# Handing one group in nine of the transposed probabilities to GpSimd in a four-layer attention stack on eight cores

## The chip, the cores and the metric

The kernel runs on all 8 cores of one Trainium2 chip. Four cores share one batch element; layers that work over all rows are computed by each core in full, and the last attention is shared out by rows. The metric is the device time in microseconds (us) of the slowest core, and a comparison is between medians of several runs. TensorE is called PE below, VectorE DVE, ScalarE ACT, GpSimd POOL and SyncE SP.

## What is computed

Four residual layers on x (2 x 1024 x 256): an attention with cosine similarity and a learned position bias (L0), a mixture of experts (L1), an attention with a given bias of 16 x 1024 x 1024 (L2), and a second attention with cosine similarity (L3). Each attention has 16 heads of 64, one shared key and value head, a causal mask, and one extra "null" key whose probability and value are added. Cut to one of the two that matter here:

```python
sim = einsum('bhid,bjd->bhij', q, k) + attn_bias        # 16 heads, 1024 x 1024, causal
attn = softmax(concat([null, sim]), axis=-1)
out = einsum('bhij,bjd->bhid', attn, v) + null_weight * null_value
x = x + layernorm(out @ Wout) * g_out
```

## The kernel before

The work goes layer by layer. An attention layer is a projection, `attend` (lines 1359 to 1671) and `merge` (from line 1674). The stage `attend` in L0 is called L0a here and in L2 it is called L2a; both work over all 1024 rows, so both use the plan `FULL`. L3a, the third use of `attend`, has `own=True`, two row blocks and its own plan.

**Tiles and groups.** The rows are 8 blocks of 128. Row block r has r+1 key tiles of 128 x 128, so a head has `TRI` = 36 tiles and `GROUPS` = 9 groups of four. The tiles are taken in the row order of the plan, and a group may hold tiles of two or three row blocks.

**One head, engine by engine.** PE makes the scores of a row block by two products per key tile (lines 1502 and 1506; L2a adds one 128-column product per row block for the mask, line 1505). DVE adds the bias and finds the minimum with one instruction per row block (`add`, line 1567). ACT takes the exponential with one instruction per row block and a read of the sums (`exps`, line 1605). PE transposes each 128 x 128 tile of float32 probabilities into one of three PSUM banks `t_ps` (`turn`, line 1518). A transposed group of 128 x 512 is then split into two 16-bit halves: ACT copies it to `pT_hi` (line 1614), DVE subtracts that from the float32 value in PSUM and writes `pT_lo` (line 1576). PE multiplies four tiles of both halves with the values, three products of 64 columns per tile, twelve per group (`weigh`, lines 1534 to 1536). The halves live in a ring of `RING` = 6 slots.

**The end of a head.** ACT takes the exponential of the null logits (`nexp`, line 1621) and copies the summed output out of PSUM (`o_sb`, line 1624). POOL subtracts for the null logits (`nprob`, line 1645, semaphore `null_diff`, which ACT's `nexp` waits for), adds the denominators (`den`, line 1653), and after DVE's reciprocal (line 1583) it runs the five instructions of `divide` (lines 1459 to 1469) that write the head's part of `O`. For heads 3 to 10 POOL also makes one 128 x 256 piece of `Wout_lo` (line 1670). The last head's `divide` runs on DVE.

**What sets the order.** Nothing is dynamic: each engine's stream is written out by loops over spots. PE's spots are the 36 tiles of each head, and DVE's and ACT's are the 9 groups. `Plan` says how many spots ahead of its first tile each row block's scores, bias add and exponential are placed, and `sums_read` and `inverted` say that the end of head u-1 is placed at group 1 of head u on ACT and DVE. PE runs `weigh` of group g behind `turn` of group g+2 (`LAG` = 2). POOL's stream for head u is `subtract(u)`, `denominators(u)`, `divide(u)`, `Wout_lo`. On the path between the engines:

```python
if j == 0:
    wait(pe, lo_ready, count(u, GROUPS, g + 1 - TURNS))       # line 1517: a bank is free
...
wait(pe, lo_ready, count(u, GROUPS, g + 1))                   # line 1527: weigh needs the low half
...
wait(a, null_diff, count(u, 1, 1))                            # ACT, finish(u), before nexp
```

Of the kernel before, what the change touches and what calls it, by code (L numbers as in the profile page):

```python
# [186 lines left out]
class Plan:  # L187
# [8 lines left out]
    inverted: int  # L196


FULL = Plan(order=(3, 4, 1, 6, 2, 7, 0, 5), bank=(0, 1, 3, 1, 3, 1, 0, 2), score=(12, 20, 17, 14, 11, 10, 10, 28),
            add=(15, 16, 26, 12, 14, 11, 13, 13), exp=(24, 7, 26, 7, 7, 4, 9, 6), sums_read=1, inverted=1)  # L200
OWN_ROWS = Plan(order=(0, 1), bank=(0, 1), score=(14, 14), add=(16, 12), exp=(8, 4), sums_read=1, inverted=1)


# [1155 lines left out]
def attend(nc, keep, tag, cosine, bias, bias_sb, bias_in, qT_dram, first_q, q_stored, split, load_next, own=False):  # L1359
# [44 lines left out]
    rden = [sb(f"rden{n}", [P, RQ]) for n in range(2)]  # L1404
    rback = [sb(f"rback{n}", [P, RQ]) for n in range(2)]
    back_ready = sem("back_ready")
    nw = [sb(f"nw{n}", [P, RQ]) for n in range(2)]
    o_null = sb("o_null", [P, RQ, DH])
    o_sb = [sb(f"o_sb{n}", [P, RQ, DH]) for n in range(2)]
# [30 lines left out]
        return count(u, RQ, p + 1 - back)  # L1440

    LAG = 2

    def g_slot(u, g):

# [2 lines left out]
    def count(u, n, c=0):  # L1448

        return u * n + c  # L1450
# [20 lines left out]
    with nc.Block() as block:  # L1471
# [16 lines left out]
        @block.tensor  # L1488
        def _(pe):
            def scores(u, p):  # L1490

                b, r = u % 2, order[p]
                if p == 0:

                    wait(pe, q_in[b], u // 2 * 32)
                wait(pe, row_added, rows_until_free(u, p))
                n = key_tiles[r] * P
                out = score_tile(p)
                keys = S - n if cosine else 0
                for c in range(0, n, ONE_BANK):  # L1500
                    w = min(ONE_BANK, n - c)
                    pe.matmul(out[:, c:c + w], q1[b][:, r * P:(r + 1) * P],  # L1502
                              K1[:, keys + c:keys + c + w], start=True, stop=False)
                    if not cosine and c + w == n:
                        pe.matmul(out[:, n - P:n], keep["ident_mask"][:, :], keep["later16"][:, :], start=False, stop=False)
                    last = pe.matmul(out[:, c:c + w], q2[b][:, r * P:(r + 1) * P],  # L1506
                                     K2[:, keys + c:keys + c + w], start=False, stop=True)
                last.then_inc(scored, 1)

            def turn(u, i):  # L1510

                if i in start:
                    wait(pe, exp_done, count(u, RQ, start.index(i) + 1))
                g, j = divmod(i, 4)
                bank = (GROUPS * u + g) % TURNS
                if j == 0:
                    wait(pe, lo_ready, count(u, GROUPS, g + 1 - TURNS))
                last = pe.transpose(t_ps[bank][:, j * P:(j + 1) * P], prob[u % 2][:, i * P:(i + 1) * P], ident[:, :])  # L1518
                if j == 3:
                    last.then_inc(turned, 1)  # L1520

            def weigh(u, g):

                slot = g_slot(u, g)
                if g == 0:
                    wait(pe, o_taken, count(u, 1, 1 - SUMS))
                wait(pe, lo_ready, count(u, GROUPS, g + 1))
                for j in range(4):
                    r, c = tiles[4 * g + j]
                    key_tile = NT - key_tiles[r] + c if cosine else c  # L1530
                    sums = o_ps[u % SUMS][:, r, :]
                    hi, lo = pT_hi[slot][:, j * P:(j + 1) * P], pT_lo[slot][:, j * P:(j + 1) * P]
                    v_hi, v_lo = V[:, key_tile, 0:DH], V[:, key_tile, DH:2 * DH]
                    pe.matmul(sums, hi, v_hi, start=c == 0, stop=False)  # L1534
                    pe.matmul(sums, hi, v_lo, start=False, stop=False)  # L1535
                    last = pe.matmul(sums, lo, v_hi, start=False, stop=c == key_tiles[r] - 1)  # L1536
                last.then_inc(pv_done, 1)

            for spot in range(H * TRI):
                for u, p in scored_before.get(spot, ()):  # L1540
                    scores(u, p)
                turn(*divmod(spot, TRI))
                late = (spot + 1) // 4 - 1 - LAG
                if (spot + 1) % 4 == 0 and late >= 0:
                    weigh(*divmod(late, GROUPS))
            for g in range(GROUPS - LAG, GROUPS):
                weigh(H - 1, g)

        @block.vector
        def _(v):  # L1550
            def add(u, p):

                par, buf, r = u % 2, u % 2, order[p]
                n = key_tiles[r] * P
                at = start[p] * P
                if p == 0:
                    if cosine:
                        wait(v, bias_in[buf][0], (u // 2 + 1) * 16)
                    wait(v, turned, count(u, GROUPS, -GROUPS))
                    wait(v, null_diff, count(u, 1, -1))  # L1560
                if not cosine:
                    wait(v, bias_in[buf][p], (u // 2 + 1) * 16)
                wait(v, scored, count(u, RQ, p + 1))
                tri = r * (r + 1) // 2 * P
                src = bias_sb[buf][:, 0:n] if cosine else bias_sb[buf][:, tri:tri + n]

                v.tensor_tensor_reduce(out=prob[par][:, at:at + n], in0=score_tile(p), in1=src,  # L1567
                                       scale=unscale, scalar=NS[:, u, r:r + 1], op0=ALU.add,
                                       op1=ALU.min, accum_out=ext[par][:, r:r + 1]).then_inc(row_added, 1)

            def split(u, g):

                slot, bank = g_slot(u, g), (GROUPS * u + g) % TURNS
                wait(v, hi_ready, count(u, GROUPS, g + 1))
                wait(v, pv_done, count(u, GROUPS, g + 1 - RING))
                v.scalar_tensor_tensor(out=pT_lo[slot][:, :], in0=t_ps[bank][:, :], scalar=P_SCALE,  # L1576
                                       in1=pT_hi[slot][:, :], op0=ALU.mult, op1=ALU.subtract).then_inc(lo_ready, 1)

            def finish(u):

                par = u % 2
                wait(v, den_ready, count(u, 1, 1))
                v.reciprocal(rden[par][:, :], den[par][:, :]).then_inc(rden_ready, 1)

            for spot in range(H * GROUPS):
                for u, p in added_before.get(spot, ()):
                    add(u, p)
                u, g = divmod(spot, GROUPS)
                split(u, g)
                if g == plan.inverted and u > 0:  # L1590
                    finish(u - 1)
            finish(H - 1)
            divide(v, H - 1)

        @block.scalar
        def _(a):
# [12 lines left out]
            def split(u, g):  # L1609

                slot, bank = g_slot(u, g), (GROUPS * u + g) % TURNS
                wait(a, turned, count(u, GROUPS, g + 1))
                wait(a, pv_done, count(u, GROUPS, g + 1 - RING))
                a.activation(pT_hi[slot][:, :], t_ps[bank][:, :], ACT.Copy, scale=P_SCALE).then_inc(hi_ready, 1)  # L1614

            def finish(u):

# [20 lines left out]
        @block.gpsimd  # L1638
        def _(pool):
            def subtract(u):  # L1640

                par = u % 2
                wait(pool, row_added, count(u, RQ, RQ))
                wait(pool, null_exp, count(u, 1, -1))
                pool.tensor_tensor(nprob[par][:, :], ext[par][:, :], NS[:, u, 0:RQ], ALU.subtract).then_inc(null_diff, 1)

            def denominators(u):

                par = u % 2
                wait(pool, null_exp, count(u, 1, 1))  # L1650
                wait(pool, exp_done, count(u, RQ, RQ))
                wait(pool, rden_ready, count(u, 1, -1))
                pool.tensor_tensor(den[par][:, :], rsum[u % 3][:, :], nexp[par][:, :], ALU.add).then_inc(den_ready, 1)

            queries_stored(pool)
            if own:
                subtract(0)
            for u in range(H):
                if not own:
                    subtract(u)  # L1660
                elif u + 1 < H:
                    subtract(u + 1)
                denominators(u)
                if u < H - 1:
                    divide(pool, u)

                if 0 <= u - SPLIT_OUT < W_TILES:
                    j = u - SPLIT_OUT
                    pool.wait_ge(w_hi, 1)
                    pool.tensor_tensor(W_lo[:, j, :], W[:, j, :], W_hi[:, j, :].bitcast(F32), ALU.subtract).then_inc(w_lo, 1)  # L1670
# [666 lines left out]
```

## Time and profile before

| what | value |
|---|---|
| median of 3 runs (lowest, highest) | 905.11 us (903.89, 906.14) |
| the profiled execution, its own time | 904.32 us |
| its span, slowest core (5) | 902.5 us |
| spans of the eight cores | 893.3 to 902.5 us |
| L0a, from 133 to 327 us: PE, DVE, ACT, POOL busy | 187.74, 187.38, 184.39, 66.50 us of 194 |
| L2a, from 527 to 723 us: PE, DVE, ACT, POOL busy | 190.23, 188.89, 184.68, 66.54 us of 196 |

The profile is of one execution, on the slowest of its cores. Times inside it are counted from the start of that core's span. PE's matmuls are pipelined and their ends are modelled, so a busy PE says little of how close PE is to its limit; the distance between the starts of two instructions says more. On DVE and ACT, too, an instruction starts before the one ahead of it has ended, so sums are made from distances between starts.

### The profile page before, as it was taken

The numbers are of one execution on the slowest core, as the hardware profiler recorded it, in microseconds if no ns is written. First come the engines' busy times: TensorE is split into PE (matmuls) and PEld (weight loads), VectorE is DVE, ScalarE is ACT, GpSimd is POOL, SyncE is SP. The second block draws the span as 40 slices with busy tenths as digits, with TensorE's granted clock in tenths as the row PEclk, the third lists the DMA queues.
The fourth block names the chain that finished last, engine by engine and source line by source line (L and its number), as shares of the span: only waits on it lengthen the run. The fifth ranks groups of instructions, "written<-read, shape, count | busy, mean of one in ns | idle before, by whom it ended". The sixth has DMA issues, their size and how long they took to land. (4 is left out here: it accounts for less than half of the span.)

```text
span 902.5 us, 21793 instructions; the slowest of 8 cores (893.3 to 902.5 us)
## 1 busy us (share of the span) xinstructions
PE 787.9 (87%) x8084; PEld 610.1 (68%) x8084; DVE 722.6 (80%) x1594; ACT 586.8 (65%) x1276; POOL 251.3 (28%) x443
## 2 busy tenths in 40 slices
PE   5768849999999979689996989999999897767985
PEld 2325437788888879478874468788888786445765
DVE  7846869999999969466694469999999968567973
ACT  2436769999999955121103269999999832557982
POOL 0900001233333324270001003333333335002640
PEclk9979979999999999799998989999999999868997
DMA  5020334356223100200003848667777020144730
GB/s 131 0 55 1 92 95 112 96 142 168 86 84 84 42 2 1 59 0 1 1 1 111 212 135 280 225 238 247 247 233 236 25 57 1 46 110 139 161 82 12
DMA packets 75817, 91.43 MB, mean 101 GB/s; under 512 B 31620, under 2 KB 53024, under 8 KB 75712
## 3 DMA queue, kind: packets, MB, share of 16 engines
q1 hardware_dynamic: 74672, 89.00, 33.9%
q8 instruction: 64, 1.05, 0.5%
q10 hardware_dynamic: 1040, 1.05, 0.4%
q14 instruction: 41, 0.34, 0.1%
HBM read 79.89 MB, written 9.35 MB: 99 GB/s over the span
## 5 line engine op out<-in xcount | busy, mean ns | idle before, releaser
L1567 DVE CUSTOM_DVE_ANT_0 L2a_prob<-L2a_s_ps,L_bias,NS 128x512 f32<-128x512 f32 (+7 forms) x128 | 101.4, 811 | 5.5 <-PE L2a_s_ps L1506 3.7
L1567 DVE CUSTOM_DVE_ANT_0 L0a_prob<-L0a_s_ps,L_bias,NS 128x512 f32<-128x512 f32 (+7 forms) x128 | 101.5, 812 | 4.2 <-PE L0a_s_ps L1506 4.2
L1605 ACT ACTIVATE L2a_prob<-L2a_prob,L2a_ext 128x512 f32<-128x512 f32 (+7 forms) x128 | 98.7, 773 | 6.2 <-DVE L2a_ext L1567 6.1
L1518 PE MATMUL L0a_t_ps<-ident,L0a_prob 128*128 128x128 f32 x576 | 101.2, 281 | 0.5 <-ACT L0a_prob L1605 0.5
L1605 ACT ACTIVATE L0a_prob<-L0a_prob,L0a_ext 128x512 f32<-128x512 f32 (+7 forms) x128 | 98.7, 773 | 4.0 <-DVE L0a_ext L1567 3.8
L1518 PE MATMUL L2a_t_ps<-ident,L2a_prob 128*128 128x128 f32 x576 | 100.4, 280 | 0.5 <-ACT L2a_prob L1605 0.5
L1576 DVE SCALAR_TENSOR_TENSOR L0a_pT_lo<-L0a_t_ps,L0a_pT_hi 128x512 f16<-128x512 f32 x144 | 94.8, 685 | 2.9 <-ACT L0a_pT_hi L1614 2.7
L1576 DVE SCALAR_TENSOR_TENSOR L2a_pT_lo<-L2a_t_ps,L2a_pT_hi 128x512 f16<-128x512 f32 x144 | 94.7, 684 | 2.8 <-ACT L2a_pT_hi L1614 2.7
L1614 ACT ACTIVATE L2a_pT_hi<-L2a_t_ps 128x512 f16<-128x512 f32 x144 | 83.3, 590 | 1.5 <-PE L2a_t_ps L1518 0.2
L1614 ACT ACTIVATE L0a_pT_hi<-L0a_t_ps 128x512 f16<-128x512 f32 x144 | 82.0, 588 | 2.2 <-PE L0a_t_ps L1518 1.4
L1518 PEld LDWEIGHTS L0a_t_ps<-ident,L0a_prob 128*128 128x128 f32 x576 | 65.6, 142 | 5.9 <-ACT L0a_prob L1605 1.0
L1534 PE MATMUL L0a_o_ps<-V,L0a_pT_hi 128*128 128x64 f16 x576 | 65.7, 193 | 2.2 <-ACT L0a_o_sb L1624 0.7
L1534 PE MATMUL L2a_o_ps<-V,L2a_pT_hi 128*128 128x64 f16 x576 | 65.7, 193 | 1.5 <-ACT L2a_o_sb L1624 0.7
L1518 PEld LDWEIGHTS L2a_t_ps<-ident,L2a_prob 128*128 128x128 f32 x576 | 64.8, 141 | 1.6 <-ACT L2a_prob L1605 1.2
L1536 PE MATMUL L0a_o_ps<-V,L0a_pT_lo 128*128 128x64 f16 x576 | 65.6, 193 | 0.0
L1535 PE MATMUL L0a_o_ps<-V,L0a_pT_hi 128*128 128x64 f16 x576 | 65.6, 193 | 0.0
L1535 PE MATMUL L2a_o_ps<-V,L2a_pT_hi 128*128 128x64 f16 x576 | 65.6, 193 | 0.0
L1536 PE MATMUL L2a_o_ps<-V,L2a_pT_lo 128*128 128x64 f16 x576 | 65.6, 193 | 0.0
L1502 PE MATMUL L0a_s_ps<-K,L_first_q 128*128 128x512 f16 x192 | 62.2, 333 | 2.9 <-PEq L105 2.2
L1502 PE MATMUL L2a_s_ps<-K,L_first_q 128*128 128x512 f16 x192 | 62.5, 330 | 2.4 <-PEq L105 1.6
L1506 PE MATMUL L2a_s_ps<-K,L_first_q 128*128 128x512 f16 x192 | 62.5, 330 | 0.0
L1506 PE MATMUL L0a_s_ps<-K,L_first_q 128*128 128x512 f16 x192 | 61.2, 332 | 0.0
(487 smaller groups left out, 2394.4 us busy)
## 6 DMA issues: line engine op xcount, KB each, us to landing
L_bias<-table SPq DMA_DIRECT2D x32, 512.0 KB, 4.7
L_bias<-in_fside_16xSxS SPq DMA_DIRECT2D x16, 512.0 KB, 6.7
L_first_q<-qT SPq DMA_DIRECT2D x28, 256.0 KB, 3.1
L_bias<-in_fside_16xSxS SPq DMA_DIRECT2D x16, 448.0 KB, 5.6
L_bias<-in_fside_16xSxS SPq DMA_DIRECT2D x16, 384.0 KB, 6.8
qT<-O SPq DMA_DIRECT2D x10, 512.0 KB, 3.8
L_bias<-in_fside_16xSxS SPq DMA_DIRECT2D x16, 320.0 KB, 4.6
L_bias<-in_fside_16xSxS SPq DMA_DIRECT2D x16, 256.0 KB, 4.0
```

The costliest lines, as they stand in the source:

```text
L1502: pe.matmul(out[:, c:c + w], q1[b][:, r * P:(r + 1) * P], K1[:, keys + c:keys + c + w], start=True, stop=False)
L1506: last = pe.matmul(out[:, c:c + w], q2[b][:, r * P:(r + 1) * P], K2[:, keys + c:keys + c + w], start=False, stop=True)
L1518: last = pe.transpose(t_ps[bank][:, j * P:(j + 1) * P], prob[u % 2][:, i * P:(i + 1) * P], ident[:, :])
L1534: pe.matmul(sums, hi, v_hi, start=c == 0, stop=False)
L1535: pe.matmul(sums, hi, v_lo, start=False, stop=False)
L1536: last = pe.matmul(sums, lo, v_hi, start=False, stop=c == key_tiles[r] - 1)
L1567: v.tensor_tensor_reduce(out=prob[par][:, at:at + n], in0=score_tile(p), in1=src, scale=unscale, scalar=NS[:, u, r:r + 1], op0=ALU.add, op ...
L1576: v.scalar_tensor_tensor(out=pT_lo[slot][:, :], in0=t_ps[bank][:, :], scalar=P_SCALE, in1=pT_hi[slot][:, :], op0=ALU.mult, op1=ALU.subtrac ...
L1605: a.activation(prob[par][:, at:at + n], prob[par][:, at:at + n], ACT.Exp, bias=ext[par][:, r:r + 1], scale=-1.0, accum_out=rsum[u % 3][:, ...
L1614: a.activation(pT_hi[slot][:, :], t_ps[bank][:, :], ACT.Copy, scale=P_SCALE).then_inc(hi_ready, 1)
```

## The change

One set, `ON_POOL = {5}` (empty for L3a), names the groups whose halves are made by POOL. For group 5 of each head ACT no longer writes `pT_hi` but a float32 copy of the transposed group in SBUF (`pT`, one buffer). DVE skips the group. POOL copies `pT` to `pT_hi` in 16 bits, waits for that, and subtracts it from `pT` into `pT_lo`. Two new semaphores count POOL's halves; PE's `weigh` waits for the one or the other, and PE's `turn` may use a bank of a POOL group again as soon as ACT has copied it. In POOL's stream the two instructions of head u+1 stand between `denominators(u)` and `divide(u)`. The plan `FULL` has another row order (row blocks 5 and 6 change places), other score banks and other spots.

```diff
-FULL = Plan(order=(3, 4, 1, 6, 2, 7, 0, 5), bank=(0, 1, 3, 1, 3, 1, 0, 2), score=(12, 20, 17, 14, 11, 10, 10, 28),
-            add=(15, 16, 26, 12, 14, 11, 13, 13), exp=(24, 7, 26, 7, 7, 4, 9, 6), sums_read=1, inverted=1)
+FULL = Plan(order=(3, 4, 1, 5, 2, 7, 0, 6), bank=(3, 0, 2, 0, 0, 2, 3, 0), score=(11, 18, 22, 15, 12, 11, 9, 18),
+            add=(14, 23, 24, 14, 17, 11, 10, 22), exp=(18, 5, 17, 6, 8, 2, 6, 3), sums_read=1, inverted=1)
+    pT = sb("pT", [P, ONE_BANK])
+    ON_POOL = {5}
+    if own:
+        ON_POOL = set()
+    def wait_low(eng, n):
+        whole, g = divmod(n, GROUPS)
+        if n < 0:
+            return
+        if g in ON_POOL:
+            eng.wait_ge(lo_ready_pool, whole * len(ON_POOL) + sum(i <= g for i in ON_POOL))
+        else:
+            eng.wait_ge(lo_ready, whole * (GROUPS - len(ON_POOL)) + g + 1 - sum(i < g for i in ON_POOL))
+    def wait_free(eng, n):
+        if n >= 0 and n % GROUPS in ON_POOL:
+            eng.wait_ge(hi_ready, n + 1)
+        else:
+            wait_low(eng, n)
...
 # PE, turn and weigh
-                    wait(pe, lo_ready, count(u, GROUPS, g + 1 - TURNS))
+                    wait_free(pe, count(u, GROUPS, g - TURNS))
-                wait(pe, lo_ready, count(u, GROUPS, g + 1))
+                wait_low(pe, count(u, GROUPS, g))
...
 # DVE, split
+                if g in ON_POOL:
+                    return
...
 # ACT, split
+                if g in ON_POOL:
+                    wait(a, lo_ready_pool, u * len(ON_POOL) + sum(i < g for i in ON_POOL))
+                    a.activation(pT[:, :], t_ps[bank][:, :], ACT.Copy, scale=P_SCALE).then_inc(hi_ready, 1)
+                else:
+                    a.activation(pT_hi[slot][:, :], t_ps[bank][:, :], ACT.Copy, scale=P_SCALE).then_inc(hi_ready, 1)
...
 # POOL
+            def split(u, g):
+                slot, n = g_slot(u, g), u * len(ON_POOL) + sum(i < g for i in ON_POOL)
+                wait(pool, hi_ready, count(u, GROUPS, g + 1))
+                wait(pool, pv_done, count(u, GROUPS, g + 1 - RING))
+                pool.tensor_copy(pT_hi[slot][:, :], pT[:, :]).then_inc(hi_ready_pool, 1)
+                wait(pool, hi_ready_pool, n + 1)
+                pool.tensor_tensor(pT_lo[slot][:, :], pT[:, :], pT_hi[slot][:, :], ALU.subtract).then_inc(lo_ready_pool, 1)
...
                     subtract(u + 1)
+                if u == 0:
+                    low_halves(0)
                 denominators(u)
+                if u + 1 < H:
+                    low_halves(u + 1)
                 if u < H - 1:
                     divide(pool, u)
```

## Rows read from the trace of the kernel before

**Rows 1.** Stages inside L0a and L2a: width, each engine's busy us (instructions), PE's granted clock
```profile
210.00:230.00 20.00, 19.90 (x290) 16.17 (x288) 20.00 (x47) 19.52 (x48) 9.46 (x16) 1.00 0.59 154
640.00:660.00 20.00, 20.00 (x298) 16.65 (x297) 19.80 (x47) 19.30 (x47) 9.44 (x16) 1.00 0.73 218
```

**Rows 2.** Line L1621, once a head: count, durations, first and last start
```profile
L1621 ACT ACTIVATE L0a_nexp<-L0a_nprob x12: 193/195/198, 188.6 to 315.4; 128x8 f32<-128x8 f32 x12
L1621 ACT ACTIVATE L2a_nexp<-L2a_nprob x6: 202/206/207, 604.8 to 663.5; 128x8 f32<-128x8 f32 x6
```

**Rows 3.** Timeline of DVE in L0a: start us, length us, instruction; a low half and what follows
```profile
275.10 0.69 DVE L1576 SCALAR_TENSOR_TENSOR L0a_pT_lo<-L0a_t_ps,L0a_pT_hi 128x512 f16<-128x512 f32 x1
275.70 0.88 DVE L1567 CUSTOM_DVE_ANT_0 L0a_prob<-L0a_s_ps,L_bias,NS 128x640 f32<-128x640 f32 x1
```

**Rows 4.** Timeline of PE in L0a: a weigh, scores, turns behind them, turns behind a weigh
```profile
275.07 0.19 PE L1534 MATMUL L0a_o_ps<-V,L0a_pT_hi 128*128 128x64 f16 x1
...
275.42 0.27 PE L1502 MATMUL L0a_s_ps<-K,L_first_q 128*128 128x256 f16 x1
...
275.64 0.60 PE L1518 MATMUL L0a_t_ps<-ident,L0a_prob 128*128 128x128 f32 x4
...
278.09 0.63 PE L1518 MATMUL L0a_t_ps<-ident,L0a_prob 128*128 128x128 f32 x4
278.56 0.19 PE L1534 MATMUL L0a_o_ps<-V,L0a_pT_hi 128*128 128x64 f16 x1
```

**Rows 5.** Timeline at the end of L0a: four turns, and the ACT copy waiting for them
```profile
321.91 0.64 PE L1518 MATMUL L0a_t_ps<-ident,L0a_prob 128*128 128x128 f32 x4
...
322.58 0.60 ACT L1614 ACTIVATE L0a_pT_hi<-L0a_t_ps 128x512 f16<-128x512 f32 x1 [0.22 <-PE L0a_t_ps L1518]
```

**Rows 6.** Groups of POOL instructions: form, count, busy us, mean ns, idle before
```profile
L163 POOL TENSOR_SCALAR Wq<-Wq,gcol 128x1024 f32<-128x1024 f32 x6 | 17.4, 2904 | 0.0
...
L693 POOL MEMSET L_first_q<- 64x2048 f16 x2 | 3.6, 1802 | 51.1 <-DVE K L747 51.1
...
L323 POOL TENSOR_SCALAR_AFFINE_SELECT ident<-ident 128x128 f32<-128x128 f32 x1 | 0.3, 292 | 0.2 <-POOL ident L321 0.2
```

**Rows 7.** Timeline of POOL for one head of L0a that has a piece of Wout_lo
```profile
269.55 0.20 POOL L1653 TENSOR_TENSOR L0a_den<-L0a_rsum,L0a_nexp 128x8 f32<-128x8 f32 x1 [6.06 <-ACT L0a_nexp L1621]
270.36 0.21 POOL L1459 TENSOR_TENSOR L0a_nw<-L0a_nexp,L0a_rden 128x8 f32<-128x8 f32 x1 [0.60 <-DVE L0a_rden L1583]
...
271.68 1.05 POOL L1466 TENSOR_TENSOR L0a_o_sb<-L0a_o_sb,L0a_rback 128x512 f32<-128x512 f32 x1
272.87 1.30 POOL L1469 TENSOR_TENSOR O<-L0a_o_sb,L0a_o_null 128x512 f32<-128x512 f32 x1
274.12 0.74 POOL L1670 TENSOR_TENSOR Wout_lo<-Wout,Wout_hi 128x256 fp32r<-128x256 f32 x1
274.80 0.22 POOL L1645 TENSOR_TENSOR L0a_nprob<-L0a_ext,NS 128x8 f32<-128x8 f32 x1
```

**Rows 8.** Timeline of ACT in the same head, from nexp to behind group 5
```profile
269.28 0.20 ACT L1621 ACTIVATE L0a_nexp<-L0a_nprob 128x8 f32<-128x8 f32 x1
...
270.45 1.24 ACT L1614 ACTIVATE L0a_pT_hi<-L0a_t_ps 128x512 f16<-128x512 f32 x2
...
273.59 0.59 ACT L1614 ACTIVATE L0a_pT_hi<-L0a_t_ps 128x512 f16<-128x512 f32 x1
274.07 0.94 ACT L1605 ACTIVATE L0a_prob<-L0a_prob,L0a_ext 128x768 f32<-128x768 f32 x1
```

**Rows 9.** Ends of L0a and L2a: last two nexp starts; L0a's last write, merge's first turn
```profile
L1621 ACT ACTIVATE L0a_nexp<-L0a_nprob x2: 198/199/200, 315.4 to 323.1; 128x8 f32<-128x8 f32 x2
L1621 ACT ACTIVATE L2a_nexp<-L2a_nprob x2: 201/203/205, 710.9 to 718.7; 128x8 f32<-128x8 f32 x2
325.94 0.69 DVE L1469 TENSOR_TENSOR O<-L0a_o_sb,L0a_o_null 128x512 f32<-128x512 f32 x1
327.46 3.41 PE L1753 MATMUL L0m_t_ps<-ident,O 128*128 128x128 f32 x16 [2.98 <-PEq L105]
```

More of the change, by code:

```diff
@@ L1406, in attend @@
     back_ready = sem("back_ready")
+    lo_ready_pool, hi_ready_pool = sem("lo_ready_pool"), sem("hi_ready_pool")
+    pT = sb("pT", [P, ONE_BANK])
     nw = [sb(f"nw{n}", [P, RQ]) for n in range(2)]
@@ L1613, in split @@
                 wait(a, pv_done, count(u, GROUPS, g + 1 - RING))
-                a.activation(pT_hi[slot][:, :], t_ps[bank][:, :], ACT.Copy, scale=P_SCALE).then_inc(hi_ready, 1)
+                if g in ON_POOL:
[3 more added lines that the diff above has]
+                    a.activation(pT_hi[slot][:, :], t_ps[bank][:, :], ACT.Copy, scale=P_SCALE).then_inc(hi_ready, 1)
             def finish(u):
@@ L1645, in subtract, with low_halves @@
                 pool.tensor_tensor(nprob[par][:, :], ext[par][:, :], NS[:, u, 0:RQ], ALU.subtract).then_inc(null_diff, 1)
+            def split(u, g):
[5 more added lines that the diff above has]
+                pool.tensor_tensor(pT_lo[slot][:, :], pT[:, :], pT_hi[slot][:, :], ALU.subtract).then_inc(lo_ready_pool, 1)
+            def low_halves(u):
+                for g in sorted(ON_POOL):
+                    split(u, g)
             def denominators(u):
```

## The prediction, made before the changed kernel was run

> **What bounds the kernel now.** I read the page first: the span is nearly the sum of its stages, and the change touches two of them, L0a and L2a. Then I read the busy time by stages [rows 1]. In L0a DVE is busy for all of 20 us, ACT for 19.52, PE for 19.90. In L2a PE is busy for all of it and DVE for 19.80. Three engines are near their limit together, so what one gives up is worth only the distance to the next. POOL is at 9.5 of 20. Next, the pace: `nexp` comes once a head, so its starts give the period [rows 2]. L0a: (315.4 - 188.6)/11 = 11.53 us. L2a: (663.5 - 604.8)/5 = 11.74.
>
> Then each engine's own need per head, from distances between starts. **DVE** in L0a never idles, so its need is the period, 11.53; one low half takes 0.60 of it (275.10 to 275.70) [rows 3]. **PE**: a weigh holds it 0.35 us (275.07 to 275.42). Two score products of 256 columns take 0.22, so one of 128 columns takes 0.055. Four turns take 0.47 behind a weigh (278.09 to 278.56) and 0.03 less behind scores, 0.44 (four last 0.60 there, 0.63 here) [rows 4]. Placing the old score spots in PE's stream, the scores stand straight behind a weigh twice a head (spots 24 and 28), so seven groups pay 0.47. PE in L0a: 72 score products x 0.055 = 3.96, turns 7 x 0.47 + 2 x 0.44 = 4.17, weighs 9 x 0.35 = 3.15, sum 11.28. L2a adds eight mask products, 0.44: 11.72. So L2a, at 11.74, already runs at PE's own pace, and L0a stands only 0.25 above it. **ACT** is at most 19.52/20 x 11.53 = 11.25.
>
> **The change, part by part.**
>
> *DVE loses one low half of nine.* L0a's DVE need falls to 10.93. It binds no more; PE is next.
>
> *PE keeps all its work.* In the new plan only spot 32 has scores straight behind a weigh, so eight turns pay 0.47: 11.31 in L0a, 11.75 in L2a. The most that the steady part can give is 0.22 a head in L0a and nothing in L2a.
>
> *ACT writes a float32 copy instead of a 16-bit one.* Its exponentials already write float32: 768 elements in 0.94, so 512 in at most 0.63, beside 0.59 for the 16-bit copy [rows 8]. Costed at nothing, at most 0.04 a head: ACT's need stays under PE's, which is its cover; without that it would add the 0.04. Its new wait, for the one buffer `pT`, is for POOL's halves a head ago and long met.
>
> *POOL's two instructions.* The subtraction has two full operands, as the write of `O`: 1.30 us. It could be 1.05, as with one operand repeated [rows 7], or as much above, 1.55, if the 16-bit operand costs extra (an estimate). No wide one-operand copy stands in the trace. An upper bound is the one-operand TENSOR_SCALAR: 2.904 for 1024 elements, with 0.2 for a small instruction [rows 6, 7] 1.54 for 512. A lower one is the MEMSET, a quarter of 1.802: 0.45. The nearest is the affine select, which reads one operand and writes one: (0.292 - 0.20)/120 = 0.77 ns an element, so 0.20 + 504 x 0.00077 = 0.59. I take 0.60. The Trainium skill (GPSIMD Engine Reference, section 4.1, Engine selection) says that one-operand elementwise work on GpSimd goes at roughly line rate. At one element a cycle of the 1.2 GHz in that page's section 1 that is, as an estimate, 0.43 plus the start; my sum would stay as it is, and the TENSOR_SCALAR row, also of one operand, speaks against it: with it the sum is the second rival's.
>
> POOL follows ACT by some 0.08 (`nexp` ends at 269.48, `den` starts at 269.55) [rows 7, 8] and its own instruction by 0.14 (272.73 to 272.87) [rows 7]. From ACT's copy to the low half: 0.08 + 0.60 + 0.14 + 1.30 = 2.12 us, where DVE needed 0.68.
>
> *PE's weigh of group 5 now waits for that.* Queued behind it on PE are the turns of group 8 and all that follows. ACT's copy starts 0.31 after the last of four turns has started (321.91 + 0.47 - 0.11 = 322.27, and 322.58) [rows 4, 5]; then 0.60 of copy, 2.12, and 0.08 for PE to follow: 3.11 us. Meanwhile PE has the rest of that turn 0.11, weigh 3, turn 6, the scores of the next head's row blocks 3, 4 and 1 (11 tiles, 1.21), weigh 4 and turn 7: 0.11 + 0.35 + 0.47 + 1.21 + 0.35 + 0.47 = 2.96, in L2a 3.12. So PE waits 0.15 a head in L0a and nothing in L2a. L0a: 11.46.
>
> *POOL's stream is moved.* `divide(u)` and `Wout_lo` now stand behind the halves of head u+1, which wait for ACT's copy of group 5; behind `divide(u)` stands `subtract(u+1)`, and ACT's `nexp(u+1)` waits for that, with ACT's next exponentials queued behind. The loop from `nexp` to `nexp`: ACT to the end of group 5's copy, 269.28 to 274.18 = 4.90, of which 0.17 is a wait (two copies 0.65 apart where one is followed after 0.48) [rows 8], so 4.73; halves 2.12; `nw` to `nprob` 270.36 to 274.80 = 4.44, without `Wout_lo` 3.76; `nprob` 0.22; ACT follows 0.08. Sum 10.91, and 11.59 in the eight heads with `Wout_lo`. In those, L0a goes at 11.59, 0.06 over now; L2a's 11.75 covers it.
>
> Steady part: L0a 7 x (11.46 - 11.53) + 8 x (11.59 - 11.53) = 0.0. L2a 15 x (11.75 - 11.74) = +0.1.
>
> *The end of each attention.* Now `nexp` of the last head follows the one before by 7.7 us in L0a, 7.8 in L2a [rows 9], as ACT runs out of other work and POOL's `subtract(15)` is long done. After the change `subtract(15)` stands behind the halves of head 15 and `divide(14)`: 4.90 + 2.12 + 3.76 + 0.22 + 0.08 = 11.08 us after the `nexp` before, in L2a as in L0a. What follows, `nexp` to DVE's last write (323.1 to 326.6, 3.5 us), stays, and PE's first turn of `merge` comes 0.8 behind that, at 327.46 [rows 9]; nothing covers it. Late by 3.4 and 3.3 us, together 6.7.
>
> *No cost.* DMA queues are not moved: SP's loads wait for `row_added` of a head two earlier. The `turn` wait comes earlier, not later. L3a's set is empty.
>
> **Sum.** 904.3 us of the profiled execution + 0.1 + 6.7 = 911.1. That execution lies 0.8 under the median of the runs shown, so the sum is 0.7% over its own base.
>
> **Rivals.**
> 1. *POOL is quick enough to leave PE the pace.* Halves of 0.08 + 0.45 + 0.14 + 1.05 = 1.72 us; the point is 1.97, where PE's wait is gone. For it: the lower bounds above. L0a then goes at 11.31, 15 x -0.22 = -3.3; the ends cost 6.7 - 0.8 = 5.9; 906.9, not slower by the measure. If PE's rounded sum is 0.05 a head too high, 1.5 less in each attention: 904. Against it: two full operands take 1.30 in the row at hand. Chance 0.16.
> 2. *The copy goes at the TENSOR_SCALAR's rate*, 1.54: 0.94 more in every loop. L0a 12.40, with `Wout_lo` 12.53, L2a 12.68: 7 x 0.87 + 8 x 1.00 + 15 x 0.94 = 28, ends 6.7 + 1.9; 941. Against it: that row multiplies by a column read from memory. Chance 0.08.
> 3. *The late `subtract(15)` costs nothing*, if something else in `merge` were later still. The trace has PE's first turn of `merge` right behind DVE's last write [rows 9], so I see none. With the steady gain of rival 1: about 900. Chance 0.06.
>
> That group 5 stays on DVE can't be: the streams are written out.
>
> **How the numbers follow.** The forecast has 0.70. A measurement of this kernel can tell about 0.3%, 2.7 us, from no change. Slower: the forecast less a little where POOL is somewhat quicker, and rival 2: 0.76. Same: rival 1 and the edge of the forecast: 0.16. Faster: rival 3 and the low end of rival 1: 0.08. The range goes from rival 1's low end, 904, up to a copy of 0.9 us: 0.3 x 30 heads + 0.6 over the sum, 921. Rival 2 stays outside.
>
> **What would show it.** The distance between the last two `nexp` of each attention: 11 us, not 7.7. The period: 11.5 in L0a, 11.6 where `Wout_lo` runs, 11.75 in L2a. POOL's copy near 0.60 and subtraction near 1.30. PE idle before weigh 5 in L0a, released by POOL; ACT idle before `nexp`, released by POOL. I am wrong if the periods fall clearly under PE's 11.31 and 11.75, if `nexp` of the last head is not late, or if DVE's instructions grow longer beside POOL's.

## The result, and the profile of the changed kernel

The changed kernel takes 913.05 us (median of 10 runs, lowest 910.29); the kernel before took 905.62 beside it. The ratio is 1.0085, with a 95% interval of 1.0065 to 1.0106, or 5.9 to 9.6 us. The forecast was 0.7% slower. The profiled execution of the changed kernel took 917.34 us with a span of 915.5, on core 3, above the median; so single distances are compared below, not spans. Some executions of either kernel are several per cent longer, at a lower granted clock on one die or both; the ratios leave them out, and where too few others were left (6, and the first two runs of 10) no ratio is given.

Two stretches, as [rows 1]: width, then busy us (instructions) of PE, weight load, DVE, ACT and POOL, and PE's granted clock.

```profile
210.00:230.00 20.00, 20.00 (x299) 16.50 (x298) 19.24 (x44) 19.48 (x49) 12.43 (x20) 1.00 0.72 161
640.00:660.00 20.00, 20.00 (x308) 17.01 (x307) 19.03 (x44) 19.23 (x48) 12.71 (x19) 1.00 0.80 198
```

DVE did give up work: 19.24 busy of 20 where it had 20.00. POOL took it: 12.43 for 9.46. PE was busy for 19.90 and now is for all of 20. What a head takes shows in the starts of `nexp`, as [rows 2]; the last two starts of each attention answer to [rows 9].

```profile
L1651 ACT ACTIVATE L0a_nexp<-L0a_nprob x8: 218/222/225, 192.9 to 273.8; 128x8 f32<-128x8 f32 x8
L1651 ACT ACTIVATE L2a_nexp<-L2a_nprob x11: 217/218/223, 589.8 to 707.0; 128x8 f32<-128x8 f32 x11
L1651 ACT ACTIVATE L0a_nexp<-L0a_nprob x2: 210/216/223, 320.4 to 331.2; 128x8 f32<-128x8 f32 x2
L1651 ACT ACTIVATE L2a_nexp<-L2a_nprob x2: 208/212/217, 718.7 to 729.7; 128x8 f32<-128x8 f32 x2
```

L0a: (273.8 - 192.9)/7 = 11.56, read more finely 11.55; before 11.53. L2a: (707.0 - 589.8)/10 = 11.72; before 11.75. So a steady head costs what it cost. The last two starts are 10.8 and 10.9 apart, for 7.7 and 7.8: 3.2 us lost at the end of each attention. In the two cores shown the account is: 14 periods +0.7 in L0a and -0.6 in L2a, the last distances +3.2 and +3.2, from the last `nexp` to the first turn of `merge` -0.4 and -0.1. Together +5.9 (by stage lengths, medians over the eight cores, +3.8 and +2.6). That is the low end of the interval. Up to the difference of the medians 1.5 us are left, and they are not settled: the stages outside L0a and L2a differ by 0.6 to 2.5 us between these two profiles, without a change in them. Right behind the late end, L0's `merge` is slower: 43.3 us from its first to its last product, for 41.6 before (medians over the cores). PE was idle for 4.94 us ahead of it, for 2.98 before, and its granted clock then stood at the lower of its two levels, 1.2 GHz, for 7 to 10 us on all eight cores, where it was 3 us on six of them before; but by the start of L2a only 0.6 us of this is left, and no run tests it.

**The end of L0a**, ACT first, then POOL, on the timeline:

```profile
320.38 0.22 ACT L1651 ACTIVATE L0a_nexp<-L0a_nprob 128x8 f32<-128x8 f32 x1
...
324.75 0.59 ACT L1642 ACTIVATE L0a_pT<-L0a_t_ps 128x512 f32<-128x512 f32 x1
...
328.33 0.60 ACT L1644 ACTIVATE L0a_pT_hi<-L0a_t_ps 128x512 f16<-128x512 f32 x1 [0.74 <-PE L0a_t_ps L1542]
331.21 0.21 ACT L1651 ACTIVATE L0a_nexp<-L0a_nprob 128x8 f32<-128x8 f32 x1 [2.28 <-POOL L0a_nprob L1675]
```

```profile
325.40 0.61 POOL L1682 CAST L0a_pT_hi<-L0a_pT 128x512 f16<-128x512 f32 x1 [4.51 <-ACT L0a_pT L1642]
326.09 1.16 POOL L1684 TENSOR_TENSOR L0a_pT_lo<-L0a_pT,L0a_pT_hi 128x512 f16<-128x512 f32 x1
327.21 0.20 POOL L1483 TENSOR_TENSOR L0a_nw<-L0a_nexp,L0a_rden 128x8 f32<-128x8 f32 x1
...
329.72 1.30 POOL L1493 TENSOR_TENSOR O<-L0a_o_sb,L0a_o_null 128x512 f32<-128x512 f32 x1
330.97 0.20 POOL L1675 TENSOR_TENSOR L0a_nprob<-L0a_ext,NS 128x8 f32<-128x8 f32 x1
```

The chain of the forecast can be followed in it: 320.38 to the copy's end at 325.34, 4.96; to `nw` at 327.21, 1.87; to `nprob` at 330.97, 3.76; to `nexp`, 0.24. The sum is 10.83. POOL never stops between its copy and `nprob`: `divide` of the head before stands in the way of the small subtraction that the last `nexp` needs. ACT's 2.28 us idle, named after POOL, are the loss in one line. The waits over twelve heads of L0a (total us, times, longest) have no such line, nor one of PE for POOL:

```profile
POOL L0a_pT_hi L1682 <- ACT L0a_pT L1642: 54.1, 12, 4.5
...
DVE L0a_pT_lo L1602 <- ACT L0a_pT_hi L1644: 4.4, 14, 1.1
ACT L0a_prob L1631 <- DVE L0a_ext L1591: 3.4, 12, 0.6
PEld L0a_s_ps L1526 <- DVE L0a_ext L1591: 2.1, 12, 0.2
```

**What sets 11.55 a head**, if neither POOL nor DVE's load does? The last two lines say where to look: scores, bias add, exponential. One head on the timeline, DVE, then ACT, then PE:

```profile
232.96 0.75 DVE L1591 CUSTOM_DVE_ANT_0 L0a_prob<-L0a_s_ps,L_bias,NS 128x512 f32<-128x512 f32 x1
...
235.15 1.29 DVE L1602 SCALAR_TENSOR_TENSOR L0a_pT_lo<-L0a_t_ps,L0a_pT_hi 128x512 f16<-128x512 f32 x2 [0.21 <-ACT L0a_pT_hi L1644]
236.35 1.01 DVE L1591 CUSTOM_DVE_ANT_0 L0a_prob<-L0a_s_ps,L_bias,NS 128x768 f32<-128x768 f32 x1
237.28 0.08 DVE L1591 DVE_READ_ACCUMULATOR2_ANT L0a_ext<- 128x1 f32 x1
```

```profile
233.81 0.72 ACT L1631 ACTIVATE L0a_prob<-L0a_prob,L0a_ext 128x512 f32<-128x512 f32 x1 [0.25 <-DVE L0a_ext L1591]
...
234.53 1.06 ACT L1644 ACTIVATE L0a_pT_hi<-L0a_t_ps 128x512 f16<-128x512 f32 x2
...
239.15 0.22 ACT L1651 ACTIVATE L0a_nexp<-L0a_nprob 128x8 f32<-128x8 f32 x1
239.25 0.61 ACT L1654 ACTIVATE L0a_o_sb<-L0a_o_ps 128x512 f32<-128x512 f32 x1
```

```profile
237.13 0.31 PE L1542 MATMUL L0a_t_ps<-ident,L0a_prob 128*128 128x128 f32 x1
237.42 0.34 PE L1526 MATMUL L0a_s_ps<-K,L_first_q 128*128 128x384 f16 x1
...
238.52 0.31 PE L1542 MATMUL L0a_t_ps<-ident,L0a_prob 128*128 128x128 f32 x1
238.66 0.38 PE L1526 MATMUL L0a_s_ps<-K,L_first_q 128*128 128x512 f16 x1
...
239.53 0.49 PE L1542 MATMUL L0a_t_ps<-ident,L0a_prob 128*128 128x128 f32 x3
239.91 0.20 PE L1558 MATMUL L0a_o_ps<-V,L0a_pT_hi 128*128 128x64 f16 x1
```

DVE adds the bias of row block 3 (512 columns) at 232.96, as soon as its scores are there; ACT has waited 0.25 for it. From that exponential on ACT works without a gap, through copies, exponentials and `nexp`, until `o_sb` ends at 239.86. PE's `weigh` of group 0, which writes into the sums that `o_sb` empties, starts 0.055 behind that, at 239.91. The three turns ahead of it take 0.33 where nothing holds PE (three times 0.109), and here 0.38, so PE has waited 0.05. From there to the next scores of row block 3 it waits no more. So a ring of waits closes from head to head: scores of row block 3, bias add, exponential, ACT's stream up to `o_sb`, `weigh` of group 0, the next scores of row block 3. ACT's part of it, 233.81 to 239.86, takes 6.04 or 6.05 us in every steady head.

A second path leaves the same add. ACT's copies of groups 6 and 7 come after the exponential; DVE's low halves wait 0.21 for those; then DVE adds the bias of row block 5 (768 columns) and reads its minimum at 237.28; and PE's scores of row block 2 (384 columns) go into the bank that this add has emptied. A score starts 0.14 after a transpose where nothing holds it (238.52, 238.66); here it takes 0.29. But PE waits again behind that, for `o_sb`, so this path, which is theory C of the texts on record, is not the tightest. Both are made of the new plan's spots. POOL is just behind: its low half ends 0.069 us before `weigh` of group 5, where 0.056 is the least that PE ever needs to follow it.

### The profile page after: what moved, and what is told of

It is laid out like the page before. It is cut to its first block and busy times, and to the rows that moved or that the text cites. A ratio compares the mean times of both kernels' runs of the same rounds, so it can differ in the third digit from the quotient of the medians.

```text
span 915.5 us, 21889 instructions; the slowest of 8 cores (900.7 to 915.5 us)
## 1 busy us (share of the span) xinstructions
PE 794.2 (87%) x8084; PEld 615.1 (67%) x8084; DVE 712.2 (78%) x1562; ACT 586.3 (64%) x1276; POOL 306.1 (33%) x507
## 5 line engine op out<-in xcount | busy, mean ns | idle before, releaser
L1602 DVE SCALAR_TENSOR_TENSOR L0a_pT_lo<-L0a_t_ps,L0a_pT_hi 128x512 f16<-128x512 f32 x128 | 85.4, 687 | 8.5 <-ACT L0a_pT_hi L1644 6.8
L1602 DVE SCALAR_TENSOR_TENSOR L2a_pT_lo<-L2a_t_ps,L2a_pT_hi 128x512 f16<-128x512 f32 x128 | 84.3, 687 | 7.4 <-ACT L2a_pT_hi L1644 6.6
L1644 ACT ACTIVATE L0a_pT_hi<-L0a_t_ps 128x512 f16<-128x512 f32 x128 | 73.1, 595 | 3.6 <-PE L0a_t_ps L1542 3.4
L1644 ACT ACTIVATE L2a_pT_hi<-L2a_t_ps 128x512 f16<-128x512 f32 x128 | 73.0, 594 | 3.2 <-PE L2a_t_ps L1542 1.7
L1542 PEld LDWEIGHTS L0a_t_ps<-ident,L0a_prob 128*128 128x128 f32 x576 | 67.9, 143 | 7.6 <-ACT L0a_prob L1631 1.5
L1542 PEld LDWEIGHTS L2a_t_ps<-ident,L2a_prob 128*128 128x128 f32 x576 | 66.8, 141 | 2.7 <-ACT L2a_prob L1631 1.1
```

## Experiments

The theory: the loss lies in the last head of each attention, where POOL's `divide` stands ahead of `subtract(15)`; the steady pace is held by the plan's own ring ("C" in the texts on record), and POOL's loop ("L") lies only just below it. The rivals: the loss lies in the steady heads; POOL's halves set the pace; the time freed on DVE is lost to the new plan.

**1. Only in the last head, `divide(14)` goes ahead of the halves.**

```diff
-                if u + 1 < H:
+                if u + 1 < H - 1:
                     low_halves(u + 1)
                 if u < H - 1:
                     divide(pool, u)
+                if u + 1 == H - 1:
+                    low_halves(u + 1)
```

Expected:

> Only the last head's order on POOL is changed back: divide(14) ahead of the halves of head 15. The theory of the ends (subtract(15) waits behind the halves and divide(14)): the last two nexp stand 7.7 to 7.9 us apart again instead of 10.8 and 10.9, the steady periods stay at 11.55 (L0a) and 11.72 (L2a), and the time falls by 5.5 to 6.3 us from 913 to about 907, close to the kernel before. The rival (the ends are covered by something else, and the cost lies in the steady part): the gap may close, but the time stays within 2 us of 913.

Measured: 905.05 us, ratio 1.0003 (0.9985 to 1.0021). All other heads go as in the changed kernel, 11.55 and 11.72. The last two starts in L0a and L2a:

```profile
L1651 ACT ACTIVATE L0a_nexp<-L0a_nprob x2: 200/209/218, 317.8 to 326.3; 128x8 f32<-128x8 f32 x2
...
L1651 ACT ACTIVATE L2a_nexp<-L2a_nprob x2: 200/212/223, 714.2 to 722.7; 128x8 f32<-128x8 f32 x2
```

They are 8.43 and 8.55 apart. One exchange, made twice in the program, takes away the whole measurable loss: that the steady heads carry it falls. But the distances were to fall to 7.7 to 7.9, and 0.8 over the kernel before is left in each.

**2. POOL subtracts only half of the columns** (from the second head on; the low halves of two tiles in 36 are left out).

```diff
-                pool.tensor_tensor(pT_lo[slot][:, :], pT[:, :], pT_hi[slot][:, :], ALU.subtract).then_inc(lo_ready_pool, 1)
+                w = ONE_BANK if u == 0 else 2 * P
+                pool.tensor_tensor(pT_lo[slot][:, 0:w], pT[:, 0:w], pT_hi[slot][:, 0:w], ALU.subtract).then_inc(lo_ready_pool, 1)
```

Expected:

> From head 1 on POOL subtracts only 256 of the 512 columns (the low halves of two tiles of group 5 are left out), so its chain is 0.5 us shorter. Theory P (POOL paces L0a, by the weigh of group 5 or by the loop with Wout_lo): the period falls from 11.55 toward PE's own 11.2 to 11.3. Theory C (a chain from the scores of row block 3 over its add and exponential, the halves of groups 6 and 7 and the add of row block 5 to the bank of row block 2's scores paces it, without POOL): 11.55 and 11.72 stay. In both the last two nexp come 0.5 us closer, 10.3 and 10.4, and the time falls by 1 us; by P by 4 to 5 us.

Measured, one execution: 911.27 us; 11.55 and 11.72 as before the edit; the last distances 10.3 and 10.4. Half a microsecond less of POOL's work changes no steady head and shows in full, 0.5, at each end. POOL doesn't set the pace of the changed kernel.

**3. The new plan alone**: DVE makes all halves.

```diff
-    ON_POOL = {5}
+    ON_POOL = set()
```

Expected:

> The new plan with DVE making all nine low halves and POOL none. If POOL's part alone makes the loss: the last nexp gaps are 7.7 again, the period is DVE's own, 11.5 to 11.6 in L0a and 11.75 in L2a, and the time is that of the kernel before, 905 to 907. The rival (the new rows and spots themselves cost): the periods go over 11.7 in L0a or 11.85 in L2a, and the time stays over 909.

Measured: 929.93 us, ratio 1.0288 (1.0255 to 1.0322). The starts in L0a, and PE's waits over seven heads:

```profile
L1651 ACT ACTIVATE L0a_nexp<-L0a_nprob x12: 202/205/207, 194.4 to 330.0; 128x8 f32<-128x8 f32 x12
```

```profile
PE L0a_o_ps L1558 <- DVE L0a_pT_lo L1602: 6.3, 7, 0.9
```

12.33 a head in L0a (12.65 in L2a), with 0.9 of waiting for DVE's low half in every head of L0a. The new plan fits one division of the work: it is 0.8 to 0.9 us a head slower when DVE has nine groups to split instead of eight. The last distances are 7.9 in L0a and 8.1 in L2a: the new plan alone, with no halves on POOL, adds 0.2 and 0.3 to the 7.7 and 7.8 of the kernel before.

**4. One spot of the new plan**: the scores of row block 3 come one spot earlier.

```diff
-FULL = Plan(order=(3, 4, 1, 5, 2, 7, 0, 6), bank=(3, 0, 2, 0, 0, 2, 3, 0), score=(11, 18, 22, 15, 12, 11, 9, 18),
+FULL = Plan(order=(3, 4, 1, 5, 2, 7, 0, 6), bank=(3, 0, 2, 0, 0, 2, 3, 0), score=(12, 18, 22, 15, 12, 11, 9, 18),
```

Expected:

> One number of the plan: the scores of row block 3 stand 12 instead of 11 spots ahead, straight behind the weigh at spot 24. Theory C: that chain starts one transpose and one switch earlier, 0.14 us, and one switch of 0.035 is saved: L0a 11.55 to about 11.40, L2a 11.72 to about 11.69, the time 2 to 3 us shorter. Theory P: POOL's chain starts at the transposes of group 5, which are not moved: L0a stays at 11.5 to 11.55. The gaps of the last nexp stay at 10.8 and 10.9 in both.

Measured, one execution: 911.96 us. L0a goes at 11.53 in the eight heads with a piece of `Wout_lo` and at 11.41 in the others, L2a at 11.66; the ends stay at 10.8 and 11.0. So the ring was the plan's. The scores now start one transpose (0.109) earlier and without the 0.034 that the first transpose behind a `weigh` costs: 11.55 less 0.14 is the 11.41 measured. That edit shortens both paths of the ring, but in the heads at 11.41 PE hardly waits at the scores of row block 2 any more. `weigh` of group 0 still starts 0.055 behind `o_sb`, after a wait of 0.05, and ACT's part still takes 6.04.

One end of a head with `Wout_lo`, POOL, then ACT:

```profile
235.43 0.72 POOL L1718 TENSOR_TENSOR Wout_lo<-Wout,Wout_hi 128x256 fp32r<-128x256 f32 x1
236.12 0.20 POOL L1675 TENSOR_TENSOR L0a_nprob<-L0a_ext,NS 128x8 f32<-128x8 f32 x1
```

```profile
235.75 0.60 ACT L1644 ACTIVATE L0a_pT_hi<-L0a_t_ps 128x512 f16<-128x512 f32 x1
236.35 0.21 ACT L1651 ACTIVATE L0a_nexp<-L0a_nprob 128x8 f32<-128x8 f32 x1
```

`nexp` starts 0.03 after `nprob` ends, and 0.60 after the copy ahead of it, where 319.91 to 320.38 = 0.47 is enough at a head without `Wout_lo` in the changed kernel: here POOL's loop through `divide` and `Wout_lo` makes ACT's part of the ring 0.11 longer, and the pace 11.53. POOL's halves set no pace. `weigh` of group 5 follows them by 0.056, the least there is, in both kinds of head, but PE has waited only 0.02 for them, and behind that it waits once more, at `weigh` of group 0 for `o_sb` (0.05 in the heads at 11.41, 0.17 in those at 11.53).

**5. POOL's halves in the old plan** (order, banks and spots of the kernel before).

Expected:

> The old rows, banks and spots with POOL's halves of group 5. The plan alone, with DVE making every half, took 12.34 us a head in L0a and 12.65 in L2a. Theory 1 (DVE's load is what the new spots can't carry; PE and POOL don't care which plan it is): the old plan with POOL's halves goes at 11.3 to 11.55 in L0a and 11.65 to 11.75 in L2a. Theory 2 (each plan fits only its own division of work): over 11.7 in L0a or over 11.85 in L2a, and more than 915 us. The gaps of the last nexp are 10.8 to 11 in both.

Measured, one execution: 913.34 us, on a chip where the kernel before took 912.57. L0a 11.44, L2a 11.68, ends 10.7 and 10.8. The old plan with POOL is a little quicker per head than the new one (11.55, 11.72), so the new plan wins nothing there.

**6. `divide(u)` ahead of the halves in every head, with the spot of 4.**

```diff
-                if u + 1 < H:
-                    low_halves(u + 1)
                 if u < H - 1:
                     divide(pool, u)
+                if u + 1 < H:
+                    low_halves(u + 1)
```

Expected:

> Row block 3's scores one spot earlier, as in the fourth experiment, and for every head POOL's divide(u) ahead of the halves of head u+1. Theory L (the 11.52 of heads 3 to 10 in the fourth experiment was POOL's loop: halves, divide, Wout_lo, subtract ahead of nexp): all steady periods of L0a are 11.41, L2a 11.66, the gap of the last nexp 8.4 and 8.5, the time about 902. Rival M (those heads are slow for another reason): 11.52 stays in them, 903. Rival N (divide now ends only as ACT's copy ends, so the halves start late and the weigh of group 5 waits): periods over 11.5 in L0a.

Measured: no interval. L0a 11.41 in all heads, those with `Wout_lo` too; L2a 11.66; ends 8.44 and 8.62. The loop through `divide` was what held 11.53.

**7. All at once, and two more spots**: 6, `subtract(15)` ahead of the halves of head 15, and `score=(12, 18, 22, 15, 12, 12, 8, 9)`.

Expected:

> As the one before, with subtract(15) ahead of the halves of head 15, and the scores of row block 7 at spot 8 and of row blocks 0 and 6 at spot 20, straight behind a weigh, which saves PE two switches of 0.035 us a head. If PE's own work paces both attentions by then: 11.34 in L0a, 11.59 in L2a, the last nexp gaps 7.7 to 7.9, the time about 898 to 899. If the scores of row blocks 0 and 6 come too late for their adds: 11.5 or more in L0a, and over 901.

Measured: ratio 1.026 (1.0171 to 1.0348); L0a 12.06; L2a 12.3 where the granted clock was 1.00, and 13.7 where it was 0.81. The scores of row blocks 0 and 6 came too late in that plan: with these two set back, 8 goes at 11.41. It tells nothing on POOL.

**8. The same with two of these spots set back**: `score=(12, 18, 22, 15, 12, 12, 9, 18)`.

Expected:

> The changed kernel with three things mended: POOL's divide(u) ahead of the halves of head u+1, subtract(15) ahead of the halves of head 15, and row block 3's scores at spot 24 and row block 7's at spot 8 (row blocks 0 and 6 stay at spot 19). If what is left is PE's own work and, in L0a, its wait for POOL at the weigh of group 5: L0a 11.37 to 11.41, L2a 11.62, the gaps of the last nexp 7.7 to 7.9, and 3 us less than the kernel before (ratio 0.996 to 0.997). If the earlier scores of row block 7 collide with a bank still in use: 11.5 or more in L0a, and no gain.

Measured: 904.46 us, ratio 1.0012 (0.9998 to 1.0027). L0a 11.41, L2a 11.63. The waits over eight heads of L0a name `o_sb`, at PE's weight load (PEld), in all eight, and POOL's halves in none:

```profile
PEld L0a_o_ps L1558 <- ACT L0a_o_sb L1654: 1.3, 8, 0.2
```

But the ends stay at 8.46 and 8.59, so `subtract(15)` had no part in what was left in 1. The waits in the last head of L0a, on core 5, point to what had:

```profile
PE L0a_o_ps L1558 <- DVE L0a_pT_lo L1602: 0.9, 2, 0.7
ACT L0a_pT_hi L1644 <- PE L0a_t_ps L1542: 0.8, 1, 0.8
...
PE L0a_o_ps L1558 <- POOL L0a_pT_lo L1684: 0.4, 1, 0.4
```

PE waits 0.4 for POOL's halves of head 15; the turn of group 8 is queued behind that `weigh`, ACT's copy behind the turn, `nexp` behind the copy. The place of the halves behind `divide(14)` is not the reason: in the changed kernel, where they stand ahead of it, PE waits as long for them (0.35 at 327.31). In the last head PE has no scores of a next head to make meanwhile.

**9. The old plan with the same order on POOL.**

Expected:

> The old plan with POOL's halves of group 5, divide(u) ahead of the halves of head u+1 and subtract(15) ahead of the halves of head 15. The old plan with POOL's halves went at 11.44 and 11.68; if the order on POOL only takes away the late ends, these stay, the last gaps are 7.7 to 7.9, and the time is 1.5 to 2 us under the kernel before (ratio 0.998). If the periods rise, divide(u) ahead of the halves delays the weigh of group 5.

Measured: 902.68 us, ratio 0.9993 (0.9976 to 1.0011); L0a 11.44, L2a 11.68, ends 8.43 and 8.43.

**10. As 8, and the last head's group 5 is split by ACT and DVE as before.**

```diff
             def split(u, g):
-                if g in ON_POOL:
+                if g in ON_POOL and u < H - 1:
...
-                if u + 1 < H:
+                if u + 1 < H - 1:
                     low_halves(u + 1)
```

This kernel ran three times. Expected of the first:

> As the mended new plan, but the last head's group 5 is split by ACT and DVE as before the change, so that POOL makes halves for heads 0 to 14 only. In the mended kernels the last nexp still came 8.4 to 8.6 us after the one before. If POOL's halves of head 15 are what is left there (PE's weigh 5 waits for them with no scores in between, and the turn of group 8 and ACT's last copy stand behind it): 7.7 us in L0a, 7.8 in L2a, the steady periods stay at 11.41 and 11.63, the time falls by 1.5 to 2 us under that of the mended new plan, ratio to the kernel before 0.997 to 1.000. If something else holds the end: 8.4 stays.

of the second:

> The kernel of the run before, timed once more, as most of its timed executions were disturbed. Its profile showed 11.41 and 11.63 us a head and the last nexp 7.9 and 8.1 us after the one before. If these make the time: ratio to the kernel before 0.997 to 1.000. If they don't, because other stages take it back: 1.000 or more.

and of the third:

> The same kernel as the last two, for a clean comparison. The distances of nexp stay: 11.41 us in L0a, 11.63 in L2a, 7.9 and 8.1 between the last two. If the two attentions are worth what their lengths say (L0a 194.1 us as before, L2a 196.6 where it was 198.1), the time is 0.995 to 1.001 of the kernel before, most likely 0.998, which a measurement can hardly tell from no change. If the time freed on DVE were worth more than PE's nearness allows, the ratio lies under 0.995.

Measured: no interval in the first two (lowest 900.35 beside 900.59 before, and 903.47 beside 908.85); in the third 904.37 us, ratio 0.9972 (0.9931 to 1.0013). The distances are the same in all three; here the ends of the first:

```profile
L1653 ACT ACTIVATE L0a_nexp<-L0a_nprob x2: 201/212/222, 318.1 to 326.1; 128x8 f32<-128x8 f32 x2
...
L1653 ACT ACTIVATE L2a_nexp<-L2a_nprob x2: 200/208/216, 710.6 to 718.7; 128x8 f32<-128x8 f32 x2
```

7.92 and 8.07: 0.5 of the 0.8 left over was POOL's halves of head 15. The last 0.3 came with the new plan, which alone, with no halves on POOL, has 7.9 and 8.1 too (3). What in the plan makes it is open; the order of the rows, in which row block 6 now comes last, was not tried alone. With the steady heads at 11.41 and 11.63 the stages are 194.0 and 196.6 us long (194.1 and 198.1 before, medians over the cores), 1.6 less. No version that was run is measurably faster than the kernel before.

## Why the prediction held, and where it did not

**The ends** (forecast +6.7): right in place and mechanism, and 1 shows that they are the loss. Measured 10.8 and 10.9 for 11.08, +6.3. Mis-sized were POOL's halves, 1.87 to `nw` and 1.92 to the low half's end instead of 2.12. "What follows stays" was off by 0.4 in L0a: `o_sb` now finds its sum ready and starts 0.11 behind `nexp`.

**POOL's two instructions**, forms as [rows 6]:

```profile
L1682 POOL CAST L0a_pT_hi<-L0a_pT x16: 609/609/611, 150.1 to 325.4; 128x512 f16<-128x512 f32 x16
L1684 POOL TENSOR_TENSOR L0a_pT_lo<-L0a_pT,L0a_pT_hi x16: 1157/1164/1168, 150.8 to 326.1; 128x512 f16<-128x512 f32 x16
```

The copy: 0.60 taken, 0.609 measured. The bound of 1.54 from the TENSOR_SCALAR, and rival 2 with it, fall. That one-operand work goes at roughly line rate (the Trainium skill, GPSIMD Engine Reference, section 4.1, Engine selection) the copy bears out, 512 elements in 0.609; the TENSOR_SCALAR in [rows 6], 1024 in 2.904, still does not. The subtraction: 1.30 taken, 1.164 measured; a 16-bit operand costs nothing extra. A subtraction of the same size in float32 alone, the one that makes `expert_w_lo`, takes 1.313 in this trace. POOL follows its own copy by 0.08, not 0.14.

**ACT's float32 copy** at no cost: right, 0.587 us, for 0.588 of the 16-bit copy before. **DVE beside a busier POOL**: its low half takes 687 ns for 685, so nothing grew. The Trainium skill (SBUF — State Buffer, section "Who interferes with whom") has a DVE instruction with at most one operand in SBUF, outside the two-port modes, not contend with GpSimd; the low half, whose other operand is in PSUM, agrees.

**The steady heads**: the sum (about nothing) was right, its reasons were not. This is the step that failed. Forecast for L0a: PE waits 0.15 at `weigh` of group 5, so 11.46, and 11.59 where `Wout_lo` runs. Measured: 11.55 in both kinds of head, no wait of PE for POOL, and `nexp` not behind POOL. Of the two forecast paces of POOL only the second shows in the new plan, at 11.53 (experiments 4 and 6), 0.06 lower than forecast and just under the ring that set 11.55. The first does not: with the ring shortened PE's wait for the halves was 0.02, not 0.15, and set nothing. What held the heads was that ring of the new plan, through ACT's stream to `o_sb`. The forecast never looked at it: it asked what each engine needs and what POOL adds, and took the spots for given. The mean of the two forecast paces, (7 x 11.46 + 8 x 11.59)/15 = 11.53, came near 11.55 by accident.

**PE's need** was nearly 0.1 too high: distances between starts in the changed kernel give 11.23 in L0a and 11.67 in L2a, for 11.31 and 11.75. The 72 score products take 3.89, not 3.96; turns (4.20) and weighs (3.14) fit. "Nothing to gain in L2a" was therefore wrong by almost 0.1 a head; experiment 8, which starts the scores straight behind a `weigh` twice more and so saves PE another 0.07, has 11.63.

**Rival 1** had its condition met: the halves took 1.92, below its point of 1.97. PE's wait did go, as it said, but 11.31 a head did not come: the plan's ring held 11.55, and 11.41 with one spot moved. A sum in it is wrong too: 0.05 a head is 0.75 us in each attention and not 1.5, so its low end, and that of the range, should have been 905.4 and not 904. **Rival 3** falls with the ends: the first turn of `merge` still comes 0.84 behind DVE's last write (334.33, 335.17).

## What to carry to other kernels

Before an engine is relieved, sum what its neighbours need: here 0.60 us a head was taken from DVE and PE stood 0.1 to 0.3 behind, so even the mended versions gain less than can be measured. Follow the last turn of the loop by itself, in the order of each engine's stream: work that a steady loop hides ahead of a small instruction stands there in full, and exchanging two entries for that turn alone took it back (ratio 1.0085, then 1.0003). A hand-made order of spots is a resource too, with rings of its own; look for who is idle just before each of its steps, not only for who is busy.

## What the runs showed of the hardware beyond what was expected

- POOL's subtraction with a 16-bit operand and result is shorter (1164 ns for 128 x 512) than that with float32 alone (1313 for `expert_w_lo`).
- The least reactions seen: PE starts 0.056 us after POOL's end, ACT 0.03. In the changed kernel the waits of `weigh` for POOL's halves and of `nexp` for `nprob` are met with 0.01 to 0.03 us to spare. They look like no wait in the table of waits, and one edit elsewhere (4) made the second part of the bound.
- The first float32 transpose behind a 16-bit `weigh` holds PE 0.034 us longer than one behind scores: what follows it starts 0.142 us or more after it in all 126 places of L0a, and 0.109 after one behind scores. In the changed kernel that is eight times a head.
